# Expert 0's tokens by tile, its up weights ahead of its down weights, scans over seven steps, the scale one step later

## The edit

Four things are done. (1) Expert 0's first two token blocks are split tile by tile as the tiles come out of the transposition; ScalarE takes the first product out of PSUM ahead of the other token blocks, and the sums of tokens are made and split tile by tile; VectorE mixes the last token blocks with the first unit's sums. (2) Expert 0 loads the up weights of a pair ahead of the down weights of the pair before, and ScalarE splits weights in that order. (3) The 16 scans are spread as 1, 2, 2, 3, 3, 3, 2 over steps 0 to 6 instead of 1, 3, 3, 3, 3, 3 over steps 0 to 5. (4) The first part of the scale moves to the end of step 6, `scale_T` from g6 of step 6 to g1 of step 7, and `scale_all` from g6 of step 7 to g2 of step 8. In the unit of the last pair VectorE no longer splits weights ahead of the first product sum.

```diff
@@ -1279,6 +1279,7 @@
         tok_full, tok_out = sem("tokens_full"), sem("tokens_out")
+        first_sums, first_hi = sem("first_tile_sums_ready"), sem("first_token_blocks_hi_done")
         t_sums, x_hi, x_lo = sem("token_sums_ready"), sem("token_blocks_hi_done"), sem("token_blocks_lo_done")
...
@@ -1296,7 +1297,7 @@
         FIRST_SEQUENCE = ([("up", 0), ("down", 0), ("up", 1)] +
-                          [half for j in range(1, PAIRS - 1) for half in (("down", j), ("up", j + 1))] + [("down", PAIRS - 1)])
+                          [half for j in range(1, PAIRS - 1) for half in (("up", j + 1), ("down", j))] + [("down", PAIRS - 1)])
         SEQUENCE = ([("up", 0), ("up", 1)] + [("down", j) for j in range(PAIRS - 1)] +
...
@@ -1307,7 +1308,7 @@
         MIXED = (0, "g0", 1, "g1", 2, "g2", 3, "g3", 4, "g4", 5, "g5", 6, "g6", "g7")
-        SCANS_AT = (1, 3, 3, 3, 3, 3)
+        SCANS_AT = (1, 2, 2, 3, 3, 3, 2)
         TILES_AT = {3: (0, 1, 2), 4: (3, 4, 5), 5: (6, 7)}
...
@@ -1644,7 +1645,7 @@
                     act.wait_ge(tok_out, e * TILES + (TT if b < 2 else TILES))
-                act.activation(xh[:, b], token_block(b), ACT.Copy).then_inc(x_hi, 1)
+                act.activation(xh[:, b], token_block(b), ACT.Copy).then_inc(first_hi if is_zero(e) else x_hi, 1)
 
...
@@ -1664,12 +1665,9 @@
                     used = weights_used(e, s, last)
-                    downs = [(owner, n, 0) for owner, n in used if sequence(owner)[n][0] == "down"]
-                    ups = iter([(owner, n, part) for owner, n in used if sequence(owner)[n][0] == "up" for part in range(3)])
+                    splits = iter([(owner, n, part) for owner, n in used for part in range(parts_of(sequence(owner)[n][0]))])
                     if unit:
-                        for owner, n, part in downs:
-                            weights_high(owner, n, part)
-                        for owner, n, part in islice(ups, 2 - len(downs)):
+                        for owner, n, part in islice(splits, 2):
                             weights_high(owner, n, part)
...
@@ -1677,7 +1675,7 @@
                                 tokens_out(e + 1, q)
-                            for owner, n, part in islice(ups, 1):
+                            for owner, n, part in islice(splits, 1):
                                 weights_high(owner, n, part)
...
@@ -1687,7 +1685,7 @@
                             scale(e, 0)
-                        for owner, n, part in [*downs, *ups]:
+                        for owner, n, part in splits:
                             weights_high(owner, n, part)
...
@@ -1706,13 +1704,19 @@
                 tokens_out(0, q)
-                if q == TT - 1:
-                    tokens_high(0, 0)
-                    tokens_high(0, 1)
-            for b in range(2, BLOCKS7):
+                if q < TT:
+                    columns = slice(q * P, (q + 1) * P)
+                    act.wait_ge(tok_out, q + 1)
+                    act.activation(xh[:, 0:2, :, columns], xf[:, 0, :, columns].rearrange("p (z k) n -> p z k n", z=2),
+                                   ACT.Copy).then_inc(first_hi, 1)
+            product_out(0, 0)
+            for q in range(TT):
+                columns = slice(q * P, (q + 1) * P)
+                act.wait_ge(first_sums, q + 1)
+                act.activation(xh[:, 2:4, :, columns], sums_of_tokens[:, :, :, columns], ACT.Copy).then_inc(first_hi, 1)
+            for b in (4, 5, 6):
                 tokens_high(0, b)
             weights_high(0, 2, 2)
-            product_out(0, 0)
             for k in range(4):
...
@@ -1965,7 +1969,7 @@
 
-                dve.wait_ge(x_hi, e * BLOCKS7 + b + 1)
+                dve.wait_ge(x_hi, (e - 1) * BLOCKS7 + b + 1)
                 dve.tensor_tensor(xl[:, b], token_block(b), xh[:, b], ALU.subtract).then_inc(x_lo, 1)
...
@@ -1989,34 +1993,71 @@
                 weights_low(0, weights, part)
-            tokens_low(0, 0)
-            tokens_low(0, 1)
-            for q in range(TT):
+
+            def tile_low(q):
+
                 columns = slice(q * P, (q + 1) * P)
-                b11, b21, b12, b22 = (xf[:, tb, 2 * z:2 * z + 2, columns] for tb in range(2) for z in range(2))
+                dve.wait_ge(first_hi, q + 1)
+                done = dve.tensor_tensor(xl[:, 0:2, :, columns], xf[:, 0, :, columns].rearrange("p (z k) n -> p z k n", z=2),
+                                         xh[:, 0:2, :, columns], ALU.subtract)
+                if q == TT - 1:
+                    done.then_inc(x_lo, 2)
+
+            def tile_sums(q):
+
+                columns = slice(q * P, (q + 1) * P)
+                b11, b12, b22 = (xf[:, tb, 2 * z:2 * z + 2, columns] for tb, z in ((0, 0), (1, 0), (1, 1)))
                 t1, t2 = (sums_of_tokens[:, k, :, columns] for k in range(2))
                 dve.wait_ge(tok_out, TT + q + 1)
                 order.mark(dve.tensor_tensor(t1, b12, b11, ALU.subtract))
                 order.settled()
-                done = dve.tensor_tensor(t2, b22, t1, ALU.subtract)
-                if q < TT - 1:
-                    order.mark(done)
-            done.then_inc(t_sums, 2)
+                dve.tensor_tensor(t2, b22, t1, ALU.subtract).then_inc(first_sums, 1)
+
+            def tile_sums_low(q):
+
+                columns = slice(q * P, (q + 1) * P)
+                dve.wait_ge(first_hi, TT + q + 1)
+                done = dve.tensor_tensor(xl[:, 2:4, :, columns], sums_of_tokens[:, :, :, columns], xh[:, 2:4, :, columns],
+                                         ALU.subtract)
+                if q == TT - 1:
+                    done.then_inc(x_lo, 2)
+
+            def block_low(b, count):
+
+                dve.wait_ge(first_hi, 2 * TT + count)
+                dve.tensor_tensor(xl[:, b], token_block(b), xh[:, b], ALU.subtract).then_inc(x_lo, 1)
+
+            for q in range(TT):
+                tile_low(q)
+            for q in range(TT):
+                tile_sums(q)
+                if q > 0:
+                    tile_sums_low(q - 1)
             b12, b22 = xf[:, 1, 0:2, :], xf[:, 1, 2:4, :]
-            dve.tensor_tensor(b12, b22, b12, ALU.subtract).then_inc(t_sums, 1)
-            tokens_low(0, 2)
-            tokens_low(0, 3)
+            dve.tensor_tensor(b12, b22, b12, ALU.subtract).then_inc(t_sums, 3)
+            tile_sums_low(TT - 1)
             b11, b21, t2 = xf[:, 0, 0:2, :], xf[:, 0, 2:4, :], sums_of_tokens[:, 1]
-            dve.wait_ge(t_sums, 2)
-            dve.wait_ge(x_lo, 1)
+            dve.wait_ge(first_sums, TT)
+            dve.wait_ge(x_lo, 2)
             dve.tensor_tensor(b11, b21, t2, ALU.subtract).then_inc(t_sums, 1)
-            for b in range(4, BLOCKS7):
-                tokens_low(0, b)
+            block_low(4, 1)
+            product_sum(0, 0, 0)
+            block_low(5, 2)
+            product_sum(0, 0, 1)
+            block_low(6, 3)
+            for k in range(2, 5):
+                product_sum(0, 0, k)
+            hidden_low(0, 0, 0)
             weights_low(0, 2, 2)
+            product_sum(0, 0, 5)
+            hidden_low(0, 0, 1)
+            product_sum(0, 0, 6)
+            hidden_low(0, 0, 2)
+            hidden_low(0, 0, 3)
 
             def unit_work(e, j, others, middle, result):
 
-                if j > 0:
+                if 0 < j < PAIRS - 1:
                     others(2)
...
@@ -2036,8 +2077,6 @@
 
-            unit_work(0, 0, lambda count: None, lambda: None, lambda t: None)
-
             def expert(e, last, ahead):
...
@@ -2061,8 +2100,8 @@
                                 lists(e + 1)
-                        if s in SCALE_AT and not last:
-                            for step in range(*SCALE_STEPS[SCALE_AT.index(s)]):
+                        if s == SCALE_AT[1] and not last:
+                            for step in range(*SCALE_STEPS[1]):
                                 scale_step(e + 1, step)
...
@@ -2079,6 +2118,9 @@
                     weights_of(4)
+                    if s in SCALE_AT[::2] and not last:
+                        for step in range(*SCALE_STEPS[SCALE_AT.index(s)]):
+                            scale_step(e + 1, step)
                     if not last:
...
@@ -2211,9 +2253,9 @@
                                 transposed(e + 1, q)
-                        if s == SCALE_AT[0] and item == "g6" and not last:
+                        if s == SCALE_AT[1] and item == "g1" and not last:
                             scale_T(e + 1)
-                        if s == SCALE_AT[1] and item == "g6" and not last:
+                        if s == SCALE_AT[2] and item == "g2" and not last:
                             scale_all(e + 1)
                         if item == "g7":
                             for owner, half in spread_at(e, s, ahead):
```

## The program it belongs to

```python
x = x + tanh(g_xattn) * attention(layernorm(x), ctx)        # first block, untouched here
xf = layernorm(x).reshape(4096, 512)
scores = softmax(xf @ router_w + router_b)                  # 8 experts
G, idx = top_k(scores.T, 1024)                              # 1024 tokens for each expert
toks = xf[idx]                                              # (8, 1024, 512)
h1 = relu(einsum('ekh,ehf->ekf', toks, w1) + b1)            # up, 512 -> 2048
eo = einsum('ekf,efh->ekh', h1, w2) + b2                    # down, 2048 -> 512
y = zeros_like(xf).at[idx].add(eo * G[..., None])
x = x + tanh(g_ffn) * y
```

## The kernel as it stood

| | |
|---|---|
| time, median of 3 (lowest to highest) | 1897.69 us (1896.28 to 1898.74) |
| profiled execution | 1898.43 us, span 1896.7 us |
| busy share: PE, DVE, ACT, POOL | 90%, 69%, 60%, 40% |
| chain that ended last | PE 59%, ACT 6%, DVE 6%, issue 2% |
| ACT writing one relu half (L1627) | 807 and 800 ns, two for each hidden chunk |
| DVE writing one low half of it (L1964) | 811 ns |
| ACT scan of one weight tile (L128) | 1043 ns, and 0.19 us to read the sum |

### Profiler output for the unedited kernel

How to read it: one execution, slowest core, us unless ns; L and a number is a source line. 1 busy time by engine, 2 the same in 40 slices (tenths; PEclk the granted TensorE clock), 3 DMA queues, 4 the chain that set the end, 5 groups by cost and what they waited for, 6 DMA issues and landing times.

```text
span 1896.7 us, 27384 instructions
## 1 busy us (share of the span) xinstructions
PE 1701.0 (90%) x9898; PEld 834.7 (44%) x9898; DVE 1310.0 (69%) x2145; ACT 1143.5 (60%) x1736; POOL 758.0 (40%) x675
## 2 busy tenths in 40 slices
PE   7678888888427899999999999999999999999997
PEld 4244454444213444444444444444444444444443
DVE  4677777754567777768767676866867777685650
ACT  2276666676205775686587478558647756864550
POOL 2166666664212343345243343424324432452221
PEclk8769999998658999999999999999999999999998
DMA  4343344343303554453453455436346544524112
GB/s 162 70 107 102 120 125 123 98 154 129 130 28 105 162 177 100 111 183 91 122 185 109 100 150 173 105 91 196 95 114 166 161 100 112 183 66 120 32 13 33
DMA packets 126047, 223.08 MB, mean 118 GB/s; under 512 B 16554, under 2 KB 61994, under 8 KB 125918
## 3 DMA queue, kind: packets, MB, share of 16 engines
q1 hardware_dynamic: 111582, 187.82, 32.1%
q0 software_dynamic: 14336, 33.56, 9.3%
HBM read 174.00 MB, written 33.55 MB: 109 GB/s over the span
## 4 chain that ended last, share of the span: by engine, by line
PE 59%; ACT 6%; DVE 6%; issue 2%; POOL 0%; DMA 0%; POOLq 0%; ACTq 0%; DVEq 0%
PE p_results L2193 11%; PE p_results L2195 11%; PE p_results L2194 11%; PE p_products L2175 8%; PE p_products L2178 8%; PE p_products L2177 8%; ACT hidden_hi L1627 2%; ACT weights_scanned L128 1%; ACT hidden L1627 1%; PE p_tokens_T L2155 1%; DVE hidden_lo L1964 1%; DVE down_weights_lo L1741 1%; PE p_tokens_T L2117 1%; DVE hidden L1941 0%; DVE first_and_sixth L1934 0%
## 5 line engine op out<-in xcount | busy, mean ns | idle before, releaser
L2193 PE MATMUL p_results<-down_weights_hi,hidden_hi 128*128 128x512 f16 x1024 | 388.1, 379 | 0.0
L2195 PE MATMUL p_results<-down_weights_hi,hidden_lo 128*128 128x512 f16 x1024 | 388.1, 379 | 0.0
L2194 PE MATMUL p_results<-down_weights_lo,hidden_hi 128*128 128x512 f16 x1024 | 388.1, 379 | 0.0
L1627 ACT ACTIVATE hidden_hi<-hidden,b_scaled,relu_scale 128x512 f16<-128x512 f32 x256 | 206.6, 807 | 263.4 <-DVE hidden L1941 220.2
L2175 PE MATMUL p_products<-token_blocks_hi,up_blocks_hi 128*128 128x512 f16 x896 | 340.7, 380 | 23.2 <-ACT first_product L1615 12.5
L2177 PE MATMUL p_products<-token_blocks_lo,up_blocks_hi 128*128 128x512 f16 x896 | 340.4, 380 | 0.0
L2178 PE MATMUL p_products<-token_blocks_hi,up_blocks_lo 128*128 128x512 f16 x896 | 340.2, 380 | 0.0
L1964 DVE TENSOR_TENSOR hidden_lo<-hidden,hidden_hi 128x512 f16<-128x512 f32 x256 | 207.7, 811 | 97.2 <-ACT hidden L1627 94.7
L465 POOL TENSOR_TENSOR probs<-exps,probs 128x512 f16<-128x512 f32 x160 | 188.9, 1185 | 136.8 <-ACT probs L508 135.3
L1502 POOL DMA_INDIRECT out_rows<-results,index_scatter x64 | 114.3, 1786 | 232.6 <-ACT results L1658 216.8
L1627 ACT ACTIVATE hidden<-hidden,b_scaled,relu_scale 128x512 f32<-128x512 f32 x256 | 204.7, 800 | 0.0
(11 more groups left out here) (317 smaller groups left out, 3183.0 us busy)
## 6 DMA issues: line engine op xcount, KB each, us to landing
weights_raw<-in_w SPq DMA_DIRECT2D x128, 512.0 KB, 5.0
weights_scanned<-in_w SPq DMA_DIRECT2D x118, 512.0 KB, 4.0
x_in<-in_x SPq DMA_DIRECT2D x8, 1024.0 KB, 5.4
x_rows<-in_x SPq DMA_DIRECT2D x8, 1024.0 KB, 6.1
q_stack<-q_hi SPq DMA_DIRECT2D x64, 128.0 KB, 3.1
out_rows<-x_rows SPq DMA_DIRECT2D x8, 1024.0 KB, 4.4
normed_rows<-x_normed SPq DMA_DIRECT2D x8, 1024.0 KB, 4.4
q_stack<-q_lo SPq DMA_DIRECT2D x32, 128.0 KB, 3.0
```

The costliest lines, as they stand in the source:

```text
L1627: done = act.activation(rows_of, hid[:, k, :], ACT.Relu, scale=relu_scale[:, bass.ds(e, 1)], bias=b1s[:, bass.ds(e * FC + chunk, 1)])
L2193: pe.matmul(py[:, t, :], high[:, tok], w2h[:, at, :], start=begin, stop=False)
L2194: pe.matmul(py[:, t, :], high[:, tok], w2l[:, at, :], start=False, stop=False)
L2195: done = pe.matmul(py[:, t, :], low[:, tok], w2h[:, at, :], start=False, stop=end)
```

## Expected

The prediction took TensorE to bound the kernel from about 600 us on, so only its waits count. Gains of 11.5 us against 14.7 us more from the later scale gave 3.2 us slower, 1900.9 us, between 1889 and 1909.

## On the chip

The edit hardly moved the run time (+0.21%).

The changed kernel takes 1901.26 us (median of 11, 1898.49 to 1904.57) against 1897.63 us before (median of 11): 3.6 us slower, a ratio of 1.0021 with a 95% interval of 1.0013 to 1.0029. The profiled execution took 1901.21 us, its span is 1899.5 us.

A forecast was written before the change was run, and what follows sets the result against it.

The forecast's parts named there:

- Expert 0's start: TensorE's idle 9.75 us at expert 0's start: taking the first product out early lets one product run inside; 2 us less.
- Steps 0 to 5 of expert 0: Up weights and fewer early scans shorten waits for first product and weights' low half, 4.2 us together; 3 us less counted.
- The unit of step 6: Down weights no longer ahead of first product sum: 1.8 us go in expert 0, 0.78 in each of six later; 6.5 together.
- The transposition's wait: At g1 of step 7, 1.1 us behind VectorE's reduction plus one 1.04 us scan: 2.1 us per expert, seven experts, 14.7 together.
- The sign: Whole kernel: 3.2 us slower; chances 0.42 for slower, 0.34 for no change, 0.24 for faster.
- The strongest way to the other side: VectorE's step 6 unit runs earlier, transposition waits 0.3 us each; about 9 us gained, 1888 us; faster given chance 0.24.

## Looking back

### Why the prediction came true, and which of its terms did not

The main cause: by the traces the change gains about 14 us, once in expert 0 and 0.94 us in each later expert, and the scale's new place takes about 17 us back. With the scale and the scans alone put back to their old places, the kernel took 1886.2 us, 15 us below the changed kernel's 1901.3 and 11 to 12 below the kernel before (1897.6 to 1898.0 in these comparisons). With the scans as before in both, moving the scale alone one step later, on VectorE and TensorE, cost 17.9 us (1886.2 to 1904.1).

Term by term, from the two traces (g0 to g7 are the eight groups of three down matmuls in each step; a unit is the work of ScalarE and VectorE on the products of one pair; a matmul is shown busy for 0.38 us where the next follows after 0.22, so 0.16 us of a wait hide behind it):

- **Expert 0's start, forecast 2 us less.** Its second unit's first product came 32.77 us after the first token transposition before, and 30.27 us now: 2.5 us less. As forecast, only one product moved into the gap. About 1.1 us of the 2.5 are luck: with the scale and scans put back and the same start, that product came at 31.39 us, 1.4 us less than before. The difference arose ahead of the waits, in TensorE's clock: from 572 to 574 us the granted clock was 1.00 in the changed kernel's profile, 0.50 in the other two.
- **Steps 0 to 5 of expert 0, forecast 3 us less.** The last token tile that is transposed in these steps was 6.47 us earlier in all, so 4.0 us. From the second unit's first product to that tile it takes 94.39 us before, 91.32 with the scale and scans put back, and 90.42 now. So the spread of the scans gives 0.9 us (the waits for the first product are 1.4 us with it and 2.5 without), and the other 3.1 are, as far as is shown, the order, up before down: with the old order put back as well it takes 94.86 us, but in a single execution in which TensorE ran at half the clock for about 3 us behind a wait of 2.01 us.
- **The unit of step 6, forecast 6.5 us less.** All seven waits are gone. With what hides it is 1.96 + 6 x 0.94 = 7.6 us. Not forecast: the split that left the front of the unit used to take 3.36 us there, and takes 1.27 us in its new place. In the old place one of GpSimd's sums of tokens (2.80 us) ran beside the first 2.3 us of it; in the new place GpSimd is idle. In the kernel before, VectorE and GpSimd:

```profile
863.17 3.36 DVE L1741 SCALAR_TENSOR_TENSOR down_weights_lo<-weights_raw,weight_scales,down_weights_hi 128x1024 f16<-128x1024 f32 x1
```

```profile
862.65 2.80 POOL L1538 TENSOR_TENSOR tokens_T<-tokens_T 128x1024 f32<-128x1024 f32 x1
```

  In the changed kernel, VectorE and then GpSimd:

```profile
863.04 1.27 DVE L1745 SCALAR_TENSOR_TENSOR down_weights_lo<-weights_raw,weight_scales,down_weights_hi 128x1024 f16<-128x1024 f32 x1
```

```profile
856.66 2.81 POOL L1539 TENSOR_TENSOR tokens_T<-tokens_T 128x1024 f32<-128x1024 f32 x1
864.46 1.05 POOL L1521 TENSOR_TENSOR up_weight_sums<-weights_raw 128x256 f32<-128x256 f32 x1 [5.00 <-DVE down_weights_lo L1745]
```

  The Trainium skill, "SBUF — State Buffer", section "SBUF: two separate sides", says that a VectorE operation with two SBUF inputs and a GpSimd operation that reads SBUF lock each other out of a shared port pair; the 3.36 against 1.27 us agree, and so does the rest of the split behind the end of the sum, 1.1 us.
- **The transposition's wait, forecast 2.1 us in each of seven experts, 14.7 us.** It waits 1.44 us, 1.60 with what hides: 11.2 us. This is the term that was mis-sized: it was 1.1 us, read from the kernel before, and 1.0 us for one of the two scans that now stand between the relus. The scans cost nothing: with them taken out of step 6 the wait was the same 10.1 us in sum. VectorE works in an unbroken row, with the down weights' split in it, up to the sum for the third of four relus; ScalarE cannot begin that relu earlier, and with the scans taken out it sat idle 1.47 us ahead of it. From there ScalarE's relus set the pace, and VectorE waits for them. In the changed kernel:

```profile
864.84 0.68 DVE L1956 TENSOR_TENSOR hidden<-p_products,first_sixth_fifth 128x512 f32<-128x512 f32 x1
865.62 0.81 ACT L1628 ACTIVATE hidden_hi<-hidden,b_scaled,relu_scale 128x512 f16<-128x512 f32 x1
867.17 0.89 DVE L1968 TENSOR_TENSOR hidden_lo<-hidden,hidden_hi 128x512 f16<-128x512 f32 x1 [0.45 <-ACT hidden L1628]
```

  What made 1.6 us of the 1.1 is the wait that went in step 6, which the prediction named here but did not price: it put TensorE 0.94 us ahead, and the end of VectorE's unit only 0.44 us (9.68 us behind the start of the last matmul ahead of the unit's products before, 9.24 now). Moved three groups later, the transposition did not wait at all, and the kernel took 1893.9 us.
- **The one-hot product at step 11, not forecast.** This product uses a matrix of zeros and ones that VectorE makes for a later expert's token lists. It waits 0.87 us in six experts, 1.03 with what hides: 6.2 us. The prediction put the later spreading of the scale at nothing and gave no reason; but VectorE takes its work in the order of its program, and its splits for the next expert, with the one-hot matrix behind them, begin only behind the spreading. From its copy of the scales to the start of that matrix it takes 17.36 us before and 17.37 us now, 2.60 of them a wait for ScalarE, whose high halves wait for GpSimd's sums of weights; so what the copy loses arrives whole. Before, the matrix was ready at 900.13 us and its product began at 900.33: only 0.2 us to spare.

```profile
897.84 2.29 DVE L1900 TENSOR_TENSOR onehot_p<-iota_p,pos_mod 128x2048 bf16<-128x2048 bf16 x1
```

```profile
900.33 0.56 PE L2139 MATMUL p_tokens_T<-carried,onehot_p 128*128 128x40 bf16 x16
```

  With transposition and spreading both moved, to g4 and g7 of step 7, the wait fell to 0.53 us and the kernel took 1889.3 us.

The sum: 6.5 + 7.6 us less, 11.2 + 6.2 us more, 3.3 us slower; the medians say 3.6. That the forecast of 3.2 us slower came out so closely is luck, since three errors cancelled: 3.5 us too much at the transposition, 6.2 us missed at the one-hot product, and 2.6 us too little gained (1.1 of them the clock of that one execution). What was right is the main mechanism: a transposition put ahead of the end of VectorE's unit must wait, in every expert. What was not right is that this wait outweighs the gains: with 11.2 us against 14.1 the kernel would have been about 3 us faster (an estimate from these sums). The sign came from the one-hot product, which the prediction did not have. The strongest way to the other side, the transposition hardly waiting since VectorE's unit starts earlier, came true in part only: with the later scale and the spread scans alone on the kernel before, where that unit still started late, the wait was 2.33 us and the kernel took 1928.3 us; in the changed kernel it is 1.44 us, not 0.3.

### What to carry to other kernels

When a small operation moves on a saturated engine, place it by when its input is ready on the producing engine, plus what stands ahead of it in that engine's own order, and count the move once for every pass of the loop. Look also at what the producing engine does behind the operation that is moved: an operation whose own result is used much later still holds up what stands behind it in that engine's order, and a consumer that had little slack (here 0.2 us) will show it. Time a bundle's parts apart: here a gain of 12 us lay inside a change that measured 3.6 us slower.

### What the runs showed of the hardware

- With the later scale and the spread scans alone on the kernel before, TensorE sat idle 2.33 to 2.34 us at seven places that look alike, and after five of them the granted clock fell to 0.50 (1.2 GHz) for about 3 us, after two it stayed at 1.00 (2.4 GHz); each fall cost 1.69 us. With expert 0's order of weights put back, a wait of 2.01 us was also followed by a granted clock of 0.50. Behind the 1.44 us of the changed kernel it stayed at 1.00 in expert 1, and the lengths of its experts agree within 0.01 us. So a wait of one length may be followed by either level. The Trainium skill, "TensorE: Matmul & The Clock Gate", section "Why this matters for your kernels", advises against long idle gaps between bursts of matmuls. The gaps here are shorter than those that its row names, and five of seven were followed by a fall all the same, so the measurement goes further than the advice; the two other gaps show that a gap of this length need not cost anything.
- A 128x1024 split on VectorE took 3.36 us where one of GpSimd's sums of tokens ran beside it, and 1.27 us in a place where GpSimd was idle.
- ScalarE's two scans of 1.04 us were free where VectorE held the unit back: with and without them the transposition waited 10.1 us in seven experts. Where the unit started late, ScalarE ran without a pause and the wait was 16.3 us; that the scans are part of that is argued from the trace, not shown by a run.
